# Feed-forward chunks whose down projection runs by tokens, and first-pass score tiles dealt by another weight

**Profiler page.** One profiled execution on the slowest core, in us unless ns is written; L12 is line 12 of the kernel. 1 busy time (PEld: TensorE's weight loads), 2 busy tenths in 40 slices (PEclk: granted clock), 3 DMA queues, 4 the chain that ended last, 5 costly groups with the idle time before them and its releaser, 6 DMA issues. The chain is left out here.

```text
span 1827.4 us, 35195 instructions
## 1 busy us (share of the span) xinstructions
PE 1737.2 (95%) x11897; PEld 941.2 (52%) x11897; DVE 1235.7 (68%) x3009; ACT 1112.9 (61%) x2607; POOL 612.8 (34%) x955
## 2 busy tenths in 40 slices
PE   6799999999988899999999999999999999999888
PEld 3333333333334456666666666666666666666543
DVE  6888888888637666666666666666666666666564
ACT  5448888888863366566566566566566666666422
POOL 6613332333332233333333333333333333333311
PEclk9779999999999999999999999999999999999999
DMA  4501111111101100000000000000000000000011
GB/s 126 159 2 46 42 37 39 46 45 34 31 28 43 43 11 13 24 13 13 24 13 13 24 13 13 24 13 12 25 12 13 24 13 13 24 13 13 20 41 41
DMA packets 57152, 54.62 MB, mean 30 GB/s; under 512 B 7570, under 2 KB 50354, under 8 KB 56982
## 3 DMA queue, kind: packets, MB, share of 16 engines
q1 hardware_dynamic: 56566, 51.18, 9.7%
q10 hardware_dynamic: 416, 1.25, 0.2%
HBM read 36.84 MB, written 11.56 MB: 26 GB/s over the span
## 5 line engine op out<-in xcount | busy, mean ns | idle before, releaser
L1542 POOL TENSOR_SCALAR room<-room,b_rden 128x256 f32<-128x256 f32 (+7 forms) x512 | 374.9, 745 | 721.4 <-DVE b_rden L1630 721.4
L1576 ACT ACTIVATE room<-room,b_neg_max 128x256 f32<-128x256 f32 (+7 forms) x512 | 393.9, 772 | 246.9 <-DVE b_neg_max L1623 246.9
L1623 DVE CUSTOM_DVE_ANT_0 room<-ps,band 128x256 f32<-128x256 f32 (+7 forms) x512 | 359.9, 754 | 151.3 <-PE ps L1731 106.0
L734 DVE TENSOR_REDUCE row_max<-ps 128x1 f32<-128x512 f32 (+2 forms) x576 | 357.5, 683 | 48.0 <-PE ps L794 45.6
L696 ACT ACTIVATE probs<-ps 128x512 f32<-128x512 f32 (+3 forms) x768 | 317.1, 508 | 54.3 <-PE ps L816 46.5
L1740 PE MATMUL ps<-identf,room 128*128 128x128 f32 x2304 | 316.1, 280 | 11.4 <-ACT pair_qk L1566 1.8
L1740 PEld LDWEIGHTS ps<-identf,room 128*128 128x128 f32 x2304 | 252.8, 141 | 108.8 <-issue 56.5
L1731 PE MATMUL ps<-pair_qk 64*128 64x512 f32 (+3 forms) x1536 | 292.6, 506 | 2.8 <-DVE b_neg_max L1623 2.8
L1640 DVE COPY probsT<-ps 128x256 f32<-128x256 f32 (+2 forms) x256 | 137.0, 540 | 106.1 <-PE ps L1740 106.1
L794 PE MATMUL ps<-stack 64*128 64x128 bf16 (+2 forms) x1280 | 179.0, 274 | 8.3 <-issue 6.8
L1731 PEld LDWEIGHTS ps<-pair_qk 64*128 64x128 f32 x1536 | 130.2, 187 | 100.9 <-issue 87.6
(11 more groups left out here) (181 smaller groups left out, 1932.6 us busy)
## 6 DMA issues: line engine op xcount, KB each, us to landing
band<-bias_rows_dram SPq DMA_DIRECT2D x64, 128.0 KB, 2.1
stack<-qk_parts_dram SPq DMA_DIRECT2D x64, 96.0 KB
qk_parts_dram<-room SPq DMA_DIRECT2D x6, 768.0 KB, 4.7
stack<-qk_parts_dram SPq DMA_DIRECT2D x64, 64.0 KB
bias_rows_dram<-bias_rows_once_dram SPq DMA_DIRECT2D x16, 192.0 KB, 3.7
w_pair<-L_attn_b_Wq SPq DMA_DIRECT2D x33, 64.0 KB, 1.9
w_pair<-L_attn_b_Wk SPq DMA_DIRECT2D x33, 64.0 KB, 2.0
w_pair<-L_attn_b_Wv SPq DMA_DIRECT2D x33, 64.0 KB, 1.9
```

Source lines behind the costliest of these rows:

```text
L734: dve.reduce_max(dst, src, AX.X).then_inc(p1_max, 1)
L1542: pool.tensor_scalar(p, p, rden[:, slot, k, h:h + 1], 1.0, ALU.mult, ALU.mult).then_inc(norm_done, 1)
L1576: act.activation(p, p, ACT.Exp, bias=mneg[:, slot, k, h:h + 1], scale=-1.0, accum_out=den[:, slot, k, h:h + 1]).then_inc(exp_done, 1)
L1623: dve.tensor_tensor_reduce(out=sc[slot][:, h, lo:lo + w], in0=psS[h][:, lo:lo + w], in1=band[par][:, h, T - w:T], scale=1.0, scalar=-LOW, ...
```

**Old kernel.**

| | before |
|---|---|
| time, median of 3 (lowest to highest) | 1830.61 us (1828.97 to 1830.89) |
| profiled execution, time and span | 1829.18 us, 1827.4 us |
| PE busy | 1737.2 us (95%) |
| PEld busy | 941.2 us (52%) |
| DVE busy | 1235.7 us (68%) |
| ACT busy | 1112.9 us (61%) |
| POOL busy | 612.8 us (34%) |
| mean granted TensorE clock | 0.983 of full speed |

**Reference program.**

```python
def attn_a(x, Wqkv, Wo, bo):                 # 16 heads of 8 numbers, rotary, causal
    q, k, v = split(x @ Wqkv); q = rope(q); k = rope(k)
    att = softmax(where(causal, q @ k.T * 8 ** -0.5, -inf))
    return (att @ v) @ Wo + bo

def attn_b(x, Wq, Wk, Wv, Wo, bo, rel):      # 16 heads of 64 numbers, causal, bias by distance
    logits = (q @ k.T + causal + pos_bias(rel)) / 64
    return (softmax(logits) @ v) @ Wo + bo

def ffn(x, w_gate, w_up, w_down):            # 128 -> 384 -> 128, int weights / 127
    h = silu(x @ wg.T) * (x @ wu.T)
    return h @ wd.T

x = x + attn_a(layernorm(x), ...)
x = x + ffn(layernorm(x), ...)
x = x + attn_b(layernorm(x), ...)
x = x + ffn(layernorm(x), ...)
```

**Patch.** In the FFNs the hidden activations become the weights of TensorE and w_down the moving operand, in blocks of 128 tokens: 12 products of 128 columns for a chunk where there were 3 of 512. y then lies by tokens in PSUM, so the copy of y by ScalarE and its transposes go away, and VectorE adds straight from the product's bank. The orders of all engines are dealt anew: transposes of the attention's output run two chunks ahead, the normalisation of the new stream in the first FFN moves from VectorE to GpSimd, its transposes go to the bank that the transposed y had, and VectorE ends chunk n - 1 before the first hidden part of n. In the attention with bias two PSUM banks are swapped by name, and its first products wait for seven chunks of the first FFN where they waited for two. In rotary attention the weight by which tiles are dealt to a step is its columns plus 212 where it was plus 128, and the running count is rounded with a phase of 13/20 or 7/20 where it was rounded up; 36 tiles for a unit stay.

```diff
--- before.py
+++ after.py
@@ -469,19 +469,21 @@
 
 LATER = 7
 MAX_T = LATER + 1
+EXP_START = 212
+PHASE = (13, 7)
 
 
 def interleave():
 
 
 
-    weight = [CH - off + P for _, _, off in SECOND_PASS for _ in range(SLOTS_1)]
+    weight = [CH - off + EXP_START for _, _, off in SECOND_PASS for _ in range(SLOTS_1)]
     order = list(range(LATER * SLOTS_1, STEPS * SLOTS_1)) + list(range(LATER * SLOTS_1))
     out, at, seen, taken = [None] * len(weight), 0, [0, 0], [0, 0]
     for place in order:
         half = 1 - place % 2
         seen[half] += weight[place]
-        upto = -(-TILES // 2 * seen[half] // sum(weight[1 - half::2]))
+        upto = (20 * (TILES // 2) * seen[half] // sum(weight[1 - half::2]) + PHASE[half]) // 20
         out[place] = (at, at + upto - taken[half])
         at += upto - taken[half]
         taken[half] = upto
@@ -926,8 +928,8 @@
     f.att, f.xb, f.xc, f.x2, f.xn, f.xnT = att, tiles(xb), [tiles(xc0), tiles(xc1)], tiles(x2), tiles(xn), xnT
     if not second:
         f.attT, f.xe = more[0], tiles(more[1])
-    gate, h, y = cut(hidden_room, (2 * CH, NH * CH, CH))
-    f.gate, f.h, f.y = gate.rearrange("p (j t) -> p j t", j=2), h.rearrange("p (j t) -> p j t", j=NH), y
+    gate, h = cut(hidden_room, (2 * CH, NH * CH))
+    f.gate, f.h = gate.rearrange("p (j t) -> p j t", j=2), h.rearrange("p (j t) -> p j t", j=NH)
     small = [cut(stats[:, k, :], (TPC * 6, TPC * 2, TPC, TPC)) for k in range(2)]
     (f.stat, f.mv, f.ve, f.rstd), (f.stat2, f.mv2, f.ve2, f.rstd2) = [
         (st.rearrange("p (t s) -> p t s", t=TPC), mv.rearrange("p (t s) -> p t s", t=TPC), ve, rstd) for st, mv, ve, rstd in small]
...
@@ -1087,14 +1089,24 @@
             pool.wait_ge(f.var2_ready, n + 1)
             pool.tensor_tensor(f.rstd2[:, :], f.ve2[:, :], g.expo[:, 0:TPC], ALU.pow).then_inc(f.rstd2_ready, 1)
 
+        def end_normal(n):
+            pool.wait_ge(f.rstd2_ready, n + 1)
+            if not known(n, 1):
+                pool.wait_ge(f.xe_T, n)
+            for t in range(TPC):
+                ins = pool.tensor_scalar(f.xe[:, t, :], f.x2[:, t, :], f.mv2[:, t, 0:1], f.rstd2[:, t:t + 1], ALU.subtract, ALU.mult)
+            ins.then_inc(f.xe_ready, 1)
+
         def body(n, i):
-            if not is_last(n):
-                with_bias(n + 1)
             if not second and not known(n, 1):
                 end_rstd_of(n - 1)
+                end_normal(n - 1)
             if not is_last(n):
                 rstd_of(n + 1)
-
+            if n + 2 < NC:
+                with_bias(n + 2)
+
+        with_bias(1)
         run(body)(pool)
 
     @block.scalar
@@ -1112,7 +1124,7 @@
 
         def end_back(n):
             act.wait_ge(f.xe_T, n + 1)
-            act.copy(g.xnT[:, ds(n * CH, CH)], f.psA).then_inc(f.xeT_ready, 1)
+            act.copy(g.xnT[:, ds(n * CH, CH)], f.psF).then_inc(f.xeT_ready, 1)
 
         def silu(n, j):
             act.wait_ge(f.gate_mm, n * NH + (j + 1))
@@ -1121,17 +1133,14 @@
             act.activation(f.gate[:, j % 2, :], f.psG[j % 2], ACT.Silu).then_inc(f.silu_done, 1)
 
         def body(n, i):
-            silu(n, 0)
             if not is_last(n):
                 att_back(n + 1)
-            silu(n, 1)
-            silu(n, 2)
-            act.wait_ge(f.y_mm, n + 1)
-            act.copy(f.y[:, :], f.psY).then_inc(f.y_ready, 1)
+            for j in range(NH):
+                silu(n, j)
+            if not second and not known(n, 1):
+                end_back(n - 1)
             if not is_last(n):
                 normal_back(n + 1)
-            if not second and not known(n, 1):
-                end_back(n - 1)
 
         run(body)(act)
 
@@ -1183,37 +1192,29 @@
 
         def end(n, i):
 
-            dve.wait_ge(f.y_T, n + 1)
+            dve.wait_ge(f.y_mm, n + 1)
             if not known(n, 1):
                 dve.wait_ge(f.x_kept, n * 16)
                 if not second:
                     dve.wait_ge(f.xe_ready, n)
-            dve.tensor_tensor(f.x2[:, :, :], f.tiles(f.psF), f.xc[i][:, :, :], ALU.add).then_inc(f.x2_ready, 1)
+            dve.tensor_tensor(f.x2[:, :, :], f.tiles(f.psY), f.xc[i][:, :, :], ALU.add).then_inc(f.x2_ready, 1)
             if not second:
                 dve.wait_ge(f.x2_ready, n + 1)
                 stats(f.x2, f.stat2, f.stats2_done)
                 variance(n, f.stat2, f.mv2, f.ve2, f.stats2_done, f.aggr2_done, f.var2_ready)
 
-        def end_normal(n):
-            dve.wait_ge(f.rstd2_ready, n + 1)
-            if not known(n, 1):
-                dve.wait_ge(f.xe_T, n)
-            norm(f.xe, f.x2, f.mv2, f.rstd2, f.xe_ready)
-
         def body(n, i):
-            hidden(n, 0)
             if not known(n, 1):
                 end(n - 1, 1 - i)
             if not is_last(n):
                 middle(n + 1, 1 - i)
-            hidden(n, 1)
+            hidden(n, 0)
             if not is_last(n):
                 middle_variance(n + 1)
+            hidden(n, 1)
             hidden(n, 2)
             if not is_last(n):
                 normal(n + 1, 1 - i)
-            if not second and not known(n, 1):
-                end_normal(n - 1)
 
         run(body)(dve)
         end(NC - 1, 1)
@@ -1222,10 +1223,7 @@
     def _(pe):
         def att_transposed(n):
             pe.wait_ge(f.att_loaded, (n + 1) * 16)
-            if not known(n, 1):
-                pe.wait_ge(f.xc_ready, n)
-                if not second and not known(n, 2):
-                    pe.wait_ge(f.silu_done, n * NH - (NH - 1))
+            pe.wait_ge(f.xc_ready, n)
             for t in range(TPC):
                 ins = pe.transpose(f.psA[:, t * P:(t + 1) * P], f.att[:, t * P:(t + 1) * P], g.identf[:, :])
             ins.then_inc(f.att_T, 1)
@@ -1247,23 +1245,26 @@
                 ins = pe.transpose(f.psT[:, t * P:(t + 1) * P], f.xn[:, t, :], g.identf[:, :])
             ins.then_inc(f.xn_T, 1)
 
-        def end_transposed(n, middles):
+        def end_transposed(n):
 
             pe.wait_ge(f.xe_ready, n + 1)
-            pe.wait_ge(f.xc_ready, middles)
             if not known(n, 1):
                 pe.wait_ge(f.xeT_ready, n)
             for t in range(TPC):
-                ins = pe.transpose(f.psA[:, t * P:(t + 1) * P], f.xe[:, t, :], g.identf[:, :])
+                ins = pe.transpose(f.psF[:, t * P:(t + 1) * P], f.xe[:, t, :], g.identf[:, :])
             ins.then_inc(f.xe_T, 1)
 
-        def y_transposed(n):
-            pe.wait_ge(f.y_ready, n + 1)
+        def down(n):
+
             if not known(n, 1):
                 pe.wait_ge(f.x2_ready, n)
             for t in range(TPC):
-                ins = pe.transpose(f.psF[:, t * P:(t + 1) * P], f.y[:, t * P:(t + 1) * P], g.identf[:, :])
-            ins.then_inc(f.y_T, 1)
+                for j in range(NH):
+                    if t == 0:
+                        pe.wait_ge(f.h_ready, n * NH + (j + 1))
+                    ins = pe.matmul(f.psY[:, t * P:(t + 1) * P], f.h[:, j, t * P:(t + 1) * P], g.wdT[:, j * P:(j + 1) * P],
+                                    start=j == 0, stop=j == NH - 1)
+            ins.then_inc(f.y_mm, 1)
 
         def gate_and_up(n, j, between=lambda: None):
             if not (known(n, 1) and j < 2):
@@ -1276,30 +1277,19 @@
 
         def body(n, i):
             pe.wait_ge(f.xnT_ready, n + 1)
-            gate_and_up(n, 0)
-            if not known(n, 1):
-                y_transposed(n - 1)
-            if not second and not is_last(n):
-                att_transposed(n + 1)
-            gate_and_up(n, 1, lambda: None if is_last(n) else projected(n + 1))
+            gate_and_up(n, 0, lambda: None if is_last(n) else projected(n + 1))
+            gate_and_up(n, 1)
             gate_and_up(n, 2)
-            if not known(n, 1):
-                pe.wait_ge(f.y_ready, n)
-            for j in range(NH):
-                pe.wait_ge(f.h_ready, n * NH + (j + 1))
-                ins = pe.matmul(f.psY, g.wdT[:, j * P:(j + 1) * P], f.h[:, j, :], start=j == 0, stop=j == NH - 1)
-            ins.then_inc(f.y_mm, 1)
+            if not second and not known(n, 1):
+                end_transposed(n - 1)
+            down(n)
             if not is_last(n):
                 normal_transposed(n + 1)
-            if second and not (isinstance(n, int) and n + 2 >= NC):
+            if n + 2 < NC:
                 att_transposed(n + 2)
-            if not second and not known(n, 1):
-                end_transposed(n - 1, NC if is_last(n) else n + 2)
-
-        if second:
-            att_transposed(1)
+
+        att_transposed(1)
         run(body)(pe)
-        y_transposed(NC - 1)
 
 
 
@@ -1404,8 +1394,8 @@
         t_done, pv_done, o_out = sem("b_transposed"), sem("b_pv"), sem("b_o_out")
         act_out, dve_out = sem("b_ring_out_act"), sem("b_ring_out_dve")
         psS = [g.ps[:, 0:T], g.ps[:, T:2 * T]]
-        psR = [g.ps[:, 2 * T + k * CH:2 * T + (k + 1) * CH] for k in range(3)]
-        psO = g.ps[:, 3 * T + CH:4 * T]
+        psR = [g.ps[:, k * CH:(k + 1) * CH] for k in (4, 5, 7)]
```

(5 more changed lines are left out.)

**Estimate beforehand.** TensorE was taken as almost always busy, its in-order queue stopping for the normalised stream in the FFNs. 1830.6 - 12 - 3 - 1 = 1814.6, rounded up to 1816 us for unseen waits, between 1806 and 1825 us.

**Effect.** The kernel needs nearly the same time, 0.47% more.

The changed kernel takes 1838.38 us (median of 5 runs, 1838.24 to 1840.76) against 1830.59 us before: ratio 1.0047, 95% interval 1.0036 to 1.0058. It is 0.5% slower, where 1816 us was forecast. The profiled span went from 1827.4 to 1836.9 us.

The account below looks back on a forecast made before the run.

Parts of the forecast that it names:

- Down projection by tokens: Both FFNs: 24 records take 3.15 us a chunk against 2.74, four transposes of y save 0.61; net 0.2 us less per chunk.
- Waits for the normalised stream shrink: Both FFNs: about 0.6 us of TensorE's 1.38 and 0.99 us waits go; 0.8 us a chunk, 12 us for 15 inner chunks.
- 1.5 us at each FFN's end: End of each FFN: y's copy, transposes and hand-overs leave the chain, 1.5 us each, 3 us together.
- The dealing is neutral: Rotary attention: new weights move 0.1 to 0.2 tiles, work stays; 1 us gained, 5 either way, at most 14 idle us at stake.
- The strongest way to the other side: Rotary attention: tile rounding stalls steps on the three-bank ring, 1.2 us a unit, 19 us in 16, 1836 us; slower: chance 0.04.

**Why the prediction was wrong.**

The main cause of the slowdown is the new dealing of first-pass tiles in rotary attention, and in it the place of the masked diagonal tiles. A unit there is the work of four heads; it has 12 steps, each with four second-pass scores, a product with v and four places for first-pass tiles between them. A masked tile starts with a product of mask and identity. With the old dealing put back and the new FFNs kept, the kernel took 1812.94 us against 1838.38: the dealing costs 25.4 us, 1.58 us in each unit, which took 25.99 us and now takes 27.57. With the new dealing kept whole and only the masked tiles moved from the first to the third place of their step, the unit fell from 27.57 to 26.02 us and the time to 1817.39 us, 21.0 of the 25.4 us. Two masked tiles moved forward in the old dealing raised the unit by 0.93 us and the time by 13.95 us.

How a masked tile at the first place costs time is seen in single steps. Its mask product takes all 128 rows of the array, so it starts 0.32 us after the step's first score and the next product 0.32 us after that. A plain tile on the other 64 rows starts within 0.01 us of the score, and where one product of 512 columns follows another on the same 64 rows it starts 0.22 us after it (a tile at 271.33 us and the next score at 271.55, with the masked tiles moved later). The Trainium skill, TensorEngine Tiling (Array Packing), Key Properties, says that changing the tiling mode drains TensorE, while the tiles of one mode work independently. The trace agrees: 0.32 us on both sides of the mask, against 0.22 us on one half and 0.01 us between opposite halves.

VectorE gets the step's first tile late and stands still, 0.32 us in a step that was looked at in both orders. Its reduction of that tile frees the one of three banks that the fourth tile needs; it now ends late, and the fourth tile blocks the product with v behind it. That step grew by 0.42 us, from 1.72 to 2.14. When VectorE read only a quarter of each tile, the fourth tile of such a step in the changed kernel started 0.11 us after the score ahead of it in place of 0.51, and the step took 1.74 us in place of 2.14: 0.40 us of it was waiting for VectorE.

The changed dealing has three steps with four tiles and a masked one first. With the masked tile moved, two of them took 1.62 and 1.61 us in place of 2.14, and the third, which has a second masked tile, 2.26 in place of 2.47. A fourth step with a masked tile first has only three tiles and gained nothing (1.45 us, then 1.48). By these steps it takes both, the masked tile at the head and a fourth tile that needs its bank.

Point by point:

- **Down projection by tokens, 3.15 us a chunk for 2.74, less 0.61 us of transposes.** Right: it takes 3.05 us in the first FFN and 3.10 in the second.
- **Waits for the normalised stream shrink, 0.8 us a chunk with the products' 0.2, and 1.5 us at each FFN's end.** The mechanism was right, the size in the first FFN too small. The waits of 1.01 and 0.37 us are gone almost whole there, since the normalisation runs beside the down projection and GpSimd normalises the finished chunk: a chunk fell by 1.39 us, from 12.25 to 10.86. In the second it fell by 0.82, from 10.76 to 9.94, with 3.6 us of new waits for the last hidden part in 8 chunks. From the last down product to the kernel's end it is 3.7 us for 5.4. The whole change without the new dealing brought 17.3 us (1830.20 to 1812.94), where 15 were forecast for the FFNs. In the traces 15.4 us of that lie behind the last transpose of the maxima, and 13.2 of these in the twelve intervals between chunks that were measured; no run separates the changes around the attention with bias.
- **The dealing is neutral, 1 us gained with 5 either way.** This is the step that failed. It took the weights' shares (0.1 to 0.2 of a tile for a step) for what moves, and the idle time of TensorE, 14 us in 450, for all that was at stake. The rounded counts moved by whole tiles, two steps from two tiles to four, and the masked tiles went to other places; and idle time bounds only a gain, not a loss. It measured 25.4 us lost.
- **The strongest way to the other side, stalls on the ring of three banks by rounding, 1.2 us a unit and 1836 us.** This is close to what happened: 1.58 us a unit and 1838.38 us. Its chance was set far too low. What it left out is the order of kinds: with all the numbers of tiles kept and the masked tiles moved within their steps, the unit took 26.02 us. With both phases at 10/20 every step had an even number of tiles, and the unit still took 27.47 us, with two masked tiles first in steps of four.

What stays open: when VectorE read only a quarter of each tile, the new dealing fell to 26.02 us a unit and the old one to 25.11. So 0.91 us between them does not need the full reductions. The old dealing itself loses 0.88 us to VectorE, so this number is no share of the masked tiles' cost: moving them later, with full reductions, also gave 26.02 us. A small part of the 0.91 hangs on their place. With short reductions and the masked tile first, two steps of the changed dealing took 1.74 us each, against 1.62 and 1.61 with full reductions and the masked tile later, 0.25 us together. In step 4 the changed dealing has two masked tiles and took 2.26 us with short reductions, where the old one has one and took 1.62. How the rest divides between numbers of tiles and masked tiles in a step is not shown; the new dealing with masked tiles later and short reductions was not run.

The weight and the phases were not run apart either. Worked out from the kernel's code, the new weight of 212 with the old rounding would move the two tiles of one step from its last two places to its first two, a masked one in front, and change no step's number of tiles. The new phases with the old weight would put masked tiles first in three of the same steps. So the new rounding, more than the weight, brings them there; what each costs in time is not shown.

**What to carry to other kernels.**

When work is dealt into the gaps of an in-order queue, look at the order of its kinds, not only at how many items a gap gets: here an item that runs alone, at the head of a gap, starved the engine that feeds on it and delayed the buffer that the last item of the gap needs. A change with two independent parts can hide a gain of 17.3 us behind a loss of 25.4; a repeating unit with a steady period (25.99 against 27.57 us) separates them in one look at the trace. Idle time of the busiest engine limits what a new order can win, and says nothing on what it can lose.

**What the runs showed of the hardware.**

- Products of 64 rows on opposite halves of the array start within 0.01 us of each other, a product that follows one of 512 columns on the same half starts 0.22 us after it, and a product on all 128 rows starts 0.32 us after the score ahead of it and holds the next one 0.32 us. The order of halves and full products is thus part of the cost.
- A trace can lack the same records in every unit. The changed kernel shows 68 mask products for 128 loads, while the run with masked tiles later, with the same products in another order, shows all 128; PE's busy time in 280 us reads 276.95 us there and 260.48 us here, and most of that gap is missing records.
- Four tiles of 128 by 128 took GpSimd 3.13 us to normalise, where VectorE took 2.01 us for four beside GpSimd's addition; this held TensorE up by little, since the transposes of that stream waited only 0.2 us in the whole first FFN.
